# Causal linear attention: score products per half of 64 tokens, with the first half's sum of s s^T applied to the second half

**Profile.** How to read it: one execution, slowest core, us unless ns; L and a number is a source line. 1 busy time by engine, 2 the same in 40 slices (tenths; PEclk the granted TensorE clock), 3 DMA queues, 4 the chain that set the end, 5 groups by cost and what they waited for, 6 DMA issues and landing times.

```text
span 236.6 us, 3970 instructions
## 1 busy us (share of the span) xinstructions
PE 218.4 (92%) x1242; PEld 92.0 (39%) x1242; DVE 176.9 (75%) x465; ACT 136.8 (58%) x246; POOL 80.1 (34%) x187
## 2 busy tenths in 40 slices
PE   7999998676979999999998999999799899999995
PEld 7834556541314242333324232442253242332324
DVE  5378789958988787888696889558859957965563
ACT  2377782163755555555556763677757676667560
POOL 5423027007344453536369918528400000000000
PEclk9999999769999999999999999999999999999998
DMA  0460000000000000000000000006557235435501
GB/s 18 108 113 0 4 3 3 0 0 0 0 3 1 0 0 3 0 0 0 4 0 4 1 0 0 3 6 183 177 148 200 63 132 151 120 110 150 147 0 44
DMA packets 14709, 11.23 MB, mean 47 GB/s; under 512 B 9295, under 2 KB 10587, under 8 KB 14683
## 3 DMA queue, kind: packets, MB, share of 16 engines
q1 hardware_dynamic: 14302, 10.94, 16.9%
q10 hardware_dynamic: 386, 0.04, 0.1%
HBM read 9.80 MB, written 1.18 MB: 46 GB/s over the span
## 4 chain that ended last, share of the span: by engine, by line
PE 68%; DVE 18%; ACT 4%; issue 4%; DMA 2%; SPq 2%; ACTq 0%; POOL 0%; DVEq 0%; POOLq 0%
PE bank L1274 12%; PE bank L1261 8%; PE bank L1424 8%; PE bank L1246 7%; PE bank L1320 7%; PE bank L1284 5%; PE bank L1292 4%; DVE gy L865 3%; PE bank L1148 3%; PE bank L1179 3%; PE bank L1433 2%; PE bank L1201 2%; PE bank L1188 2%; PE bank L1237 2%; SPq L297 2%
## 5 line engine op out<-in xcount | busy, mean ns | idle before, releaser
L1112 ACT ACTIVATE hid<-bank,b_f,down 128x512 f32<-128x512 f32 x64 | 46.7, 773 | 18.5 <-PE bank L1320 18.5
L678 DVE TENSOR_TENSOR om<-bank,causal_q 128x512 f32<-128x512 f32 x64 | 40.8, 681 | 6.2 <-PE bank L1261 6.2
L865 DVE SCALAR_TENSOR_TENSOR gy<-bank,b_f,gateb 128x512 f32<-128x512 f32 x32 | 23.8, 747 | 15.5 <-PE bank L1424 15.3
L1424 PE MATMUL bank<-hid,w 128*64 128x512 f32 x128 | 34.5, 617 | 0.2 <-ACT hid L1112 0.2
L1015 ACT ACTIVATE qh<-bank 128x512 f16<-128x512 f32 x32 | 19.1, 596 | 23.2 <-PE bank L1246 23.2
L1274 PE MATMUL bank<-om,s 128*64 128x512 f32 x128 | 31.2, 606 | 0.0
L706 DVE TENSOR_TENSOR ql<-bank,qh 128x512 f16<-128x512 f32 x32 | 22.1, 690 | 11.6 <-ACT qh L1015 11.3
L1320 PE MATMUL bank<-xT,w_hi 128*128 128x512 f16 x64 | 24.5, 383 | 0.0
L1320 PE MATMUL bank<-xT,w_lo 128*128 128x512 f16 x64 | 24.3, 379 | 0.0
L1261 PE MATMUL bank<-qh,sTm 64*128 64x512 f16 x64 | 22.0, 379 | 2.1 <-DVE ql L706 1.3
L1020 ACT ACTIVATE aT<-bank 128x512 f32<-128x512 f32 x32 | 19.1, 598 | 8.2 <-PE bank L1274 8.1
(11 more groups left out here) (221 smaller groups left out, 394.8 us busy)
## 6 DMA issues: line engine op xcount, KB each, us to landing
gateb<-gate_d SPq DMA_DIRECT2D x64, 128.0 KB, 3.0
out_dram<-res SPq DMA_DIRECT2D x8, 128.0 KB, 1.9
w_raw<-in_L_ffn_W_dram SPq DMA_DIRECT2D x2, 256.0 KB
q_raw<-in_L_attn_Q_dram SPq DMA_DIRECT2D x2, 128.0 KB, 3.9
w<-in_L_ffn_W_dram SPq DMA_DIRECT2D x1, 256.0 KB
e_raw<-in_L_attn_E_dram SPq DMA_DIRECT2D x1, 128.0 KB
gate_d<-gT SPq DMA_DIRECT2D x4, 32.0 KB, 2.1
hid<-in_itok_BS_dram SPq DMA_DIRECT2D x5, 16.0 KB
```

The lines of the kernel that those rows point to most:

```text
L678: dve.tensor_tensor(om8[:, n, :, :], bank[OM_BANK[n % 4]][:, :].rearrange("p (h t) -> p h t", t=P), causal_q[:, :].unsqueeze(1).broadcast_ ...
L865: dve.scalar_tensor_tensor(out=gy[:, u, k, :], in0=bank[3 + k][:, :], scalar=b2_f[:, k:k + 1], in1=gateb[:, u, k, :], op0=ALU.add, op1=ALU ...
L1112: act.activation(hid[:, e, :], bank[e % 2][:, :], ACT.Gelu, bias=b1_f[:, e:e + 1], scale=down[:, 1:2]).then_inc(hid_ready, 1)
L1424: mm = pe.matmul(bank[3 + k][o:o + D, :], w2[:, 2 * k + par, :], hid[:, 2 * k + par, :], start=True, stop=True)
```

**Timings so far.**

| what | value |
|---|---|
| median of three runs | 236.09 us |
| the profiled execution: its own time, its span | 238.34 us, 236.6 us |
| busy over the span: PE, DVE, ACT, POOL | 92%, 75%, 58%, 34% |
| PE busy between 70 and 90 us | 19.54 of 20.00 us, clock 1.00 |
| DVE and ACT busy in the same 20 us | 16.11 us and 11.54 us |
| mask (DVE L678), 128x512, x64 | 40.8 us, 681 ns each |
| q_lower (DVE L706), 128x512, x32 | 22.1 us, 690 ns each |
| q_upper (ACT L1015) and a_copy (ACT L1020), 128x512, x32 each | 596 and 598 ns each |
| copies of 256 columns: z (ACT L960), h (DVE L684) | 0.38 us, 0.42 us |
| weigh (PE L1274), 128x512 f32, x128 | 31.2 us |
| omega (PE L1261), 64x512 f16, x192 | 376 to 379 ns each, overlapping |
| mix (PE L1284), x8 in one group | 1.94 us |

**Reference program.**

```python
def attn(s, Q, E):                      # s = layernorm(h), (b, 128, 64)
    qs = jnp.einsum('bti,hij->bhtj', s, Q)
    Omega = jnp.einsum('bhtj,buj->bhtu', qs, s)
    Omega = Omega * jnp.tril(jnp.ones((n_t, n_t)))
    es = jnp.einsum('hij,buj->bhui', E, s)
    return jnp.einsum('bhtu,bhui->bti', Omega, es)
h = h + attn(layernorm(h), Q, E)
```

**Patch.** Each tile of 128 tokens is taken as two halves of 64. The scores are computed within a half only, as products of 64 rows by 64 columns in the four quadrants of the array, for two tiles at a time (j is 0 or 1 in a group); the causal mask is 64 x 64 and one bank of masked scores now holds two tiles. For the second half, what the first half contributes is q M, with M the sum of s s^T over the first half: `moment` makes M in fp32 for the next group, ScalarE and VectorE split it into fp16 high and low (`m_upper`, `m_lower`), on the diagonal blocks of a matrix for even and odd heads that is zero elsewhere, and `carry` adds q M as three fp16 products into the bank of the second half ahead of `weigh`. The scaling by `down` moves from the mask to `a_copy`. Setup gains two memsets of POOL for the fp16 pair (`m_hi`, `m_lo`) and the first group's `moment`, `m_upper` and `m_lower`, before `attend(0)`. `mix` reads `aT` in runs of 64 columns.

```diff
+        om8 = sb("om8", [P, 2, 2, 2 * HP, D])
+        m_hi = sb("m_hi", [P, TG, P], F16)
+        m_lo = sb("m_lo", [P, TG, P], F16)
+        aT = sb("aT", [P, 2, 2, 2, HP * D])
...
-        OM_BANK = [5, 6, 7, 1]
+        CH = P // 2
+        OM_BANK = [(5, 6), (7, 1)]
+        A_BANK = [3, 2]
+        M_BANK = 7
...
-            def mask(g, t):
-
-                wait(dve, a_done, (g - 1) * TG + t + 1)
-                dve.wait_ge(om_done, g * TG + t + 1)
-                for n in (2 * t, 2 * t + 1):
-                    dve.tensor_tensor(om8[:, n, :, :], bank[OM_BANK[n % 4]][:, :].rearrange("p (h t) -> p h t", t=P),
-                                      causal_q[:, :].unsqueeze(1).broadcast_to([P, HP, P]), ALU.mult).then_inc(om_ready, 1)
+            def mask(g, j):
+
+                wait(dve, a_done, (g - 1) * 2 + j + 1)
+                dve.wait_ge(om_done, g * 2 + j + 1)
+                for par in range(2):
+                    dve.tensor_tensor(om8[:, j, par, :, :],
+                                      bank[OM_BANK[j][par]][:, :].rearrange("p (h t) -> p h t", t=CH),
+                                      causal[:, :].unsqueeze(1).broadcast_to([P, 2 * HP, CH]),
+                                      ALU.mult).then_inc(om_ready, 1)
+
+            def m_lower(g):
+
+                dve.wait_ge(m_hi_ready, (g + 1) * 2)
+                for par in range(2):
+                    r = slice(par * D, par * D + D)
+                    dve.tensor_tensor(m_lo[r, :, r], bank[M_BANK][r, 0:TG * D].rearrange("p (t d) -> p t d", d=D),
+                                      m_hi[r, :, r], ALU.subtract).then_inc(m_ready, 1)
...
                     fold_biases()
-                mask(g, 1)
                 if left >= 1:
                     q_lower(g + 1, 1 - u, 1)
...
-                mask(g, 2)
+                mask(g, 1)
+                if left >= 2:
+                    s_lower(g + 2)
                 if left >= 1:
                     q_lower(g + 1, 1 - u, 2)
-                if left >= 2:
-                    s_lower(g + 2)
...
-                mask(g, 3)
...
                     sum_stats(g - 1)
+                if left >= 1:
+                    m_lower(g + 1)
...
-            def a_copy(g, t):
-                act.wait_ge(a_done, g * TG + t + 1)
+            def a_copy(g, j):
+                act.wait_ge(a_done, g * 2 + j + 1)
                 wait(act, r_done, g)
-                act.activation(aT[:, :, t * P:(t + 1) * P], a_bank(g, t)[:, :].rearrange("p (a t) -> p a t", t=P),
-                               ACT.Copy).then_inc(a_ready, 1)
+                for c in (1, 0):
+                    act.activation(aT[:, j, :, c, :], bank[A_BANK[c]][:, :].rearrange("p (t a) -> p t a", t=2),
+                                   ACT.Copy, scale=down[:, 0:1]).then_inc(a_ready, 1)
+
+            def m_upper(g):
+                act.wait_ge(m_done, g + 1)
+                for par in range(2):
+                    r = slice(par * D, par * D + D)
+                    act.activation(m_hi[r, :, r], bank[M_BANK][r, 0:TG * D].rearrange("p (t d) -> p t d", d=D),
+                                   ACT.Copy).then_inc(m_hi_ready, 1)
...
                 a_copy(g, 0)
-                a_copy(g, 1)
                 if left >= 1:
                     q_upper(g + 1, 1 - u, 3)
...
-                a_copy(g, 2)
...
-                a_copy(g, 3)
+                a_copy(g, 1)
+                if left >= 1:
+                    m_upper(g + 1)
...
-            def omega(g, u, t):
-
-                wait(pe, om_ready, g * 2 * TG + 2 * t - 2)
-                if t == 0:
+            def omega(g, u, j):
+
+                wait(pe, om_ready, (g - 1) * 4 + 2 * j + 2)
+                if j == 0:
                     pe.wait_ge(sT_ready, g + 1)
                     pe.wait_ge(q_used, (g + 1) * HP)
-                tt = slice(t * P, (t + 1) * P)
+                else:
+                    pe.wait_ge(m_ready, (g + 1) * 2)
                 upper, lower = (sTm, sTs), (sTs, sTm)
-                for k, (sx, qx) in enumerate(((upper, qh), (upper, ql), (lower, qh))):
+                for t in range(2):
+                    cols = slice(t * HP * CH, (t + 1) * HP * CH)
+                    for k, (sx, qx) in enumerate(((upper, qh), (upper, ql), (lower, qh))):
+                        for c in range(2):
+                            x = (2 * j + t) * P + c * CH
+                            for par in range(2):
+                                r = slice(par * D, par * D + D)
+                                mm = pe.matmul(bank[OM_BANK[j][par]][c * CH:(c + 1) * CH, cols],
+                                               sx[par][r, u, x:x + CH], qx[r, u, :, x:x + CH],
+                                               start=(k == 0), stop=(k == 2))
+                mm.then_inc(om_done, 1)
+
+            def moment(g, u):
+
+                pe.wait_ge(s32_ready, g + 1)
+                if g == 0:
+                    pe.wait_ge(q_used, 3)
+                for t in range(TG):
                     for par in range(2):
-                        r = slice(par * D, par * D + D)
-                        mm = pe.matmul(bank[OM_BANK[(2 * t + par) % 4]][:, :], sx[par][r, u, tt], qx[r, u, :, tt],
-                                       start=(k == 0), stop=(k == 2))
-                mm.then_inc(om_done, 1)
-
-            def weigh(g, u, t):
-
-                if t == 0:
+                        mm = pe.matmul(bank[M_BANK][par * D:par * D + D, t * D:(t + 1) * D], s32[0:CH, u, t, :],
+                                       s32[0:CH, u, t, :], start=True, stop=True)
+                mm.then_inc(m_done, 1)
+
+            def carry(g, u, j):
+
+                if j == 0:
+                    pe.wait_ge(m_ready, (g + 1) * 2)
+                    pe.wait_ge(bank2_read, g + 1)
+                wait(pe, a_ready, g * 4 + 2 * j - 1)
+                for t in range(2):
+                    x = (2 * j + t) * P + CH
+                    for k, (m, qx) in enumerate(((m_hi, qh), (m_hi, ql), (m_lo, qh))):
+                        pe.matmul(bank[A_BANK[1]][:, t * HP * CH:(t + 1) * HP * CH], m[:, 2 * j + t, :],
+                                  qx[:, u, :, x:x + CH], start=(t == 0 and k == 0), stop=False)
+
+            def weigh(g, u, j):
+
+                if j == 0:
                     pe.wait_ge(s32_ready, g + 1)
-                if t == 1:
-                    pe.wait_ge(bank2_read, g + 1)
-                wait(pe, a_ready, g * TG + t - 1)
-                pe.wait_ge(om_ready, (g * TG + t + 1) * 2)
-                for par in range(2):
-                    mm = pe.matmul(a_bank(g, t)[par * D:par * D + D, :], s32[:, u, t, :],
-                                   om8[:, 2 * t + par, :, :].rearrange("p a t -> p (a t)"), start=True, stop=True)
+                wait(pe, a_ready, g * 4 + 2 * j)
+                pe.wait_ge(om_ready, g * 4 + 2 * j + 2)
+                for t in range(2):
+                    cols = slice(t * HP * CH, (t + 1) * HP * CH)
+                    for par in range(2):
+                        for c in range(2):
+                            r = slice(c * CH, (c + 1) * CH)
+                            mm = pe.matmul(bank[A_BANK[c]][par * D:par * D + D, cols], s32[r, u, 2 * j + t, :],
+                                           om8[r, j, par, t * HP:(t + 1) * HP, :],
+                                           start=(c == 0), stop=(c == 0 or t == 1))
                 mm.then_inc(a_done, 1)
...
                 omega(g, u, 0)
-                omega(g, u, 1)
                 if left >= 1:
                     project(g + 1, 1 - u, 0)
                 if not first:
@@ -1343,14 +1399,13 @@
                     project(g + 1, 1 - u, 1)
                 if left == 2:
                     spread_peaks()
-                omega(g, u, 2)
-                omega(g, u, 3)
+                omega(g, u, 1)
+                carry(g, u, 0)
                 if left >= 1:
                     project(g + 1, 1 - u, 2)
                 if left == 0:
                     turn_x(0, 0, bank[4])
                 weigh(g, u, 0)
-                weigh(g, u, 1)
                 if left == 2:
                     pe.wait_ge(scale_ready, 3)
                 if not first:
@@ -1363,10 +1418,12 @@
                     project(g + 1, 1 - u, 3)
                 if left >= 2:
                     turn(g + 2)
-                weigh(g, u, 2)
+                carry(g, u, 1)
                 if left == 0:
                     logits(1, 1, 0, bank[4])
-                weigh(g, u, 3)
+                weigh(g, u, 1)
+                if left >= 1:
+                    moment(g + 1, 1 - u)
```

More of the change, by code:

```diff
@@ L72, in lm_tower @@
         fold = sb("fold", [P, D])
-        causal = sb("causal", [P, P])
-        causal_q = sb("causal_q", [P, P])
+        causal = sb("causal", [P, D])
         ones = sb("ones", [P, P])
@@ L153, in lm_tower @@
         ql = sb("ql", [P, 2, HP, GC], F16)
-        om8 = sb("om8", [P, 2 * TG, HP, P])
```

(54 more changed lines are left out.)

**Effect.** New time over old: 1.0315, so slower.

The kernel became slower: 244.85 us, median of four runs (242.76 to 246.2), against 237.04 us for the kernel before on the same chips. The ratio of the means is 1.0315 with a 95% interval of 1.0202 to 1.0429.

A forecast was written before the change was run, and what follows sets the result against it. TensorE was taken as the attention's bound: 0.8 us a group saved, about 1 us a group stalled, first group 1.2 us longer, last 1.5 shorter, a sum close to nothing: 236 us, range 229.5 to 243.

The forecast's parts named there:

- TensorE's own work: Per attention group: omega and weigh save 3.0 us, carry adds about 1.4, moment about 0.8; net some 0.8 us less.
- The steady seam: Between two groups: TensorE stalls about 1 us a group, which takes back the 0.8 us saved.
- The chain: From the last weigh through copies, m_upper, m_lower, next mask and q_lower(0): about 5.3 us, beside 4.3 us of TensorE work.
- The first group's extra: At the first group: about 1.2 us more for its own moment and split.
- The end: In the last group, which has no moment or split to make: about 1.5 us shorter.
- The other side named in the prediction: Quadrants overlap incompletely, omega and weigh save only half, each group 1 us longer: 244 us; slower by over 2%, chance 0.28.

**Why the prediction was wrong.**

The forecast was 236 us, 229.5 to 243; the kernel took 244.85 us, ratio 1.0315 to the kernel before.

**The main cause.** The call that makes the low half of the carried sum (`m_lower`) stands in VectorE's program ahead of the next group's first mask, and waits 1.6 to 2.3 us for ScalarE at each seam, where one group of four tiles ends and the next begins. The call itself takes 0.9 us. All of VectorE's later work starts that much later, and TensorE waits for it. With that one call moved behind the first mask and the first `q_lower` (the low half of the queries), and nothing else changed, the kernel took 236.36 us, 0.998 of the time before.

**TensorE's own work: right, a little small.** The prediction had `omega` (the scores) and `weigh` (scores times s) at 0.75 and 1.0 us for two tiles, `carry` (the carried sum's products) at 0.7, `moment` (the sum itself) at 0.8 us a group and a net 0.8 us a group less. Measured are 0.78, 1.02 (0.91 for the second two tiles), 0.79 and 0.30 us. With `m_lower` moved a steady group lasts 11.28 us against 12.38 before the change, 1.1 us less; the quadrants alone, without the carried sum, bring 10.2 us a group and 223.88 us in all.

**The steady seam: right in size.** The prediction said "a stall of about 1 us a group, which takes back the 0.8 us". TensorE waits 1.44 us for `q_lower`, and a steady group lasts 12.55 us against 12.38. The chain was put at about 5.3 us, though its named steps add up to 4.8, and TensorE's work beside it at 4.3; from the last `weigh` to the queries' products that wait for it the trace has 5.2 us, with 3.7 of them filled.

**The first group's extra: right.** It was forecast at 1.2 us; counted from the same point of the embeddings the first mask comes 1.0 us later. The end, from the last group's first mask on, is 3.1 us shorter, where 1.5 were forecast; why it is twice as much was not looked for. If all seams had been like the steady one, these would give 7 x 0.2 + 1.0 - 3.1, an estimate of about 1 us less than the kernel before.

**The step that failed** is pricing one seam and taking it for all seven: the forecast's sum has nothing for the extra work that VectorE does at some seams, and nothing for the clock. At the first seam VectorE also has 3.3 us of embedding statistics, which ScalarE needs before it can make the high part of the next queries; at the fourth it has 1.3 us of weight peaks. Before the change the statistics followed directly on the group's own work, 10.1 us after group 0's first mask; behind the wait for the sum's high half they began 14.0 us after it, and the queries' products that depend on them 19.7 instead of 15.9 us after it. Of the 3.9 us by which the statistics are late, 2.5 are the wait and `m_lower`, and 1.3 were lost inside group 0, where TensorE waited 3.13 us for `q_lower` instead of 1.51 and then ran at a lower clock. TensorE came to its last work ahead of them no earlier than before and was idle for 5.11 us, against 1.47. The periods that start with groups 0 and 3 grew by 3.6 and 1.5 us. Moving just this extra work ahead of the waiting call took the idle time to 2.55 us and the kernel to 238.65 us.

**A follow-up cost that was not foreseen.** After those 5.1 us without work TensorE ran at a granted clock of 0.50 to 0.56 for some 6 us, and the second period took 15.3 us, where it was 11.75 before the change. With 20 products of no use in the gap the clock stayed at 1.00, the period took 12.9 us and the whole 241.84 us. So 2.3 us of the loss are this half clock. The whole is not a clean measure of it, since in that kernel the clock fell at a later seam instead, for 1.4 us.

**The other side named in the prediction** (244 us) had the right size for the wrong reason: it let the quadrants overlap only half. The trace shows four products starting within 0.02 us of each other and the next four 0.11 us later. The Trainium skill says in TensorEngine Tiling (Array Packing), Key Properties, that tiles work independently; the trace agrees, with these starts.

**Where the rest of the 1.1 us a group went.** Even with the call moved the kernel is only level with the one before: four of its seven periods gain (1.1, 1.1, 1.0 and 1.4 us), but the first two are still 1.1 and 1.3 us longer than before, the last is 1.6 us longer, and the 1.0 us ahead of the first mask are still there. TensorE was idle for 2.73 us at its first seam, and the clock was 0.52 between 72 and 74 us; inside its first group it was 0.67 from 50 to 60 us, against 0.96 before. That the clock is what makes its first two periods longer is read from its profile, and not tested by a run of its own.

**What to carry to other kernels.**

When a change takes work off the busiest engine, follow the in-order programs of the other engines across the point where two iterations meet: a new short call that waits there delays everything behind it, and is cheap only if it stands behind all that the busiest engine will ask for first. Do not price one steady iteration and multiply; look at each seam for one-time work that shares the queue, and put such work into the new wait rather than behind it. An idle gap on TensorE costs more than its length when the granted clock falls after it. Before two profiles are compared by their times, check that they agree at a point that the change does not touch.

**What the runs showed of the hardware.**

- Four 64x64 products side by side ran as fast as one full one: in fp16 with 256 columns a set of four starts 0.11 us after the last one, each product with its own load of weights, while a single 128x128 product of 256 columns (`carry`) also takes 0.11 us.
- Leaving the quadrants for the full array cost little: the first `carry` starts 0.20 us after the last set of `omega`, against the 0.11 us of a step, so about 0.1 us. The forecast had nothing for this.
- After 5.1 us without work the granted clock was 0.50 (1.2 GHz) between 72 and 74 us and 0.56 between 74 and 78; in the run with the gap filled it was 1.00 throughout. Idle times of 1.44 us at the steady seams left it at 1.00. In between it went either way: 2.76 us at the fourth seam of the changed kernel left it at 1.00, and 2.77 us at the same place of the kernel with the filled gap were followed by 0.50. So were 2.73 us at the first seam with `m_lower` moved (0.52) and 2.55 us with VectorE's extra work moved (0.51).
